# The score shifts of an attention and mixture-of-experts block: high part on ScalarE, low part on VectorE, transposes at the slot's end

## The chip, the cores and the metric

The kernel runs on one core of one Trainium2 chip. The metric is the device time of one execution in microseconds (us): the median of the runs shown. TensorE (PE) multiplies matrices, VectorE (DVE) and ScalarE (ACT) work on elements, GpSimd (POOL) does the same and issues indirect DMAs, SyncE (SP) issues most other DMAs. Every engine works through its own list in order; semaphores order the engines among each other.

## The reference

One transformer block over 16 samples of 256 tokens and 128 features. The part around the change is the attention:

```
h = layernorm(x) * (1 + ca) + sa
q, k, v = rope(h @ WQ.T + bq), rope(h @ WK.T + bk), h @ WV.T + bv      # 16 heads of 8
attn = softmax(causal(q k.T / sqrt(8)));  x = x + ga * ((attn v) @ Wo.T + bo)
h = layernorm(x) * (1 + cb) + sb
x = x + gb * top2_of_8_experts(h)        # gelu(h w_fc + b_fc) w_proj + b_proj
```

## The kernel before

For each sample the kernel computes the scores twice. A first pass finds, for each query and head, the largest score; a second pass computes them transposed (keys on partitions, so that the result can be multiplied with the values as it is) and takes the exponential. The maximum is subtracted in the second pass by the matmul itself: minus the maximum, split in a high part rounded to the matmul's number format and a low part that holds the rest, stands in two extra rows of the query matrix. These are **the shifts**, and they are what the change is about.

The order of all of this is written out by hand. A step `t` is one sample, and each has 12 slots `n` (`UNITS`); every engine's `emit` loops over the slots, and tables say what is done in which slot, for which sample (0: the step's own, 1: the next, -1: the one before). The names used further on, for slot n:

- M n: the score matmul of the first pass and its mask, `scores_for_max(n)` (L1651 and L1653 where n is a multiple of 3, else L1658 and L1660). It waits until VectorE has reduced slot n - 2, as it has two PSUM banks.
- R n: VectorE's reduction of that bank, `maxima_of(n)` (L1422).
- S n: the score matmul of the second pass, `scores` (L1676), and E n: its exponential on ScalarE, `exp` (L930). S n waits for E n-2.
- Four heads make a group g (0 to 3), and a group takes three slots: after R 2, R 5, R 8 and R 11 the maxima of a group are whole.

The way of a group's shifts in the kernel before: in slots 2, 5, 8 and 11 (`SHIFT_AT`), right behind R n, VectorE makes the high part (L1436) and, once that is written, the low part (L1438). In slots 4, 7, 10 and, of the next step, 1 (`USES`, entries `sh0` to `sh3`) TensorE transposes the small array (`shift_turned`, L1686, a pair of transposes), between M n and S n. In the same slot ScalarE, ahead of E n, copies the result out of PSUM (`shift_out`, L945) and issues a small DMA into the query matrix (L948). The first S that needs it comes four slots after the transposes (S 8, S 11, S 2, S 5).

Other work in the slots, by the same tables: slot 4 the residual and its statistics on VectorE, slot 5 (in every other step) the expert choice's `top` (L1167), slot 6 the normalisation z2 (L1036) and the low part of q (`low`, L1380), slot 9 the statistics of a coming sample. On TensorE: slot 8 v and a transpose of z2, slot 9 the router, slot 11 the transposes of the heads (`heads0`, `heads1`, L1720), slot 0 the matmuls for k, slot 2 those for q. `heads0` uses the PSUM bank that `sh2` had before, so it waits for ScalarE's copy of `sh2`. From step 4 on, even steps rank the experts on VectorE ("even sample" below), odd ones sort rows by indirect DMA on GpSimd ("odd sample"). GpSimd also masks half of the exponentials (L756), and in slot 7 scales z2 (L801) as soon as VectorE has written it.

After the last step the experts' tiles follow (from about 350 us on); the change doesn't touch them.

## Time and profile before

| | |
|---|---|
| Median of 3 runs | 525.97 us (524.42 to 527.35) |
| The profiled execution's own time | 526.29 us, its span 524.5 us |
| PE, PEld busy | 452.9 us (86%), 331.4 us (63%) |
| DVE, ACT, POOL busy | 397.7 us (76%), 314.6 us (60%), 333.2 us (64%) |
| Chain that ended last, by engine | PE 43%, DVE 30%, issue 11%, DMA 5%, POOL 5% |

Busy time is the time in which an engine had an instruction under way, waits inside an instruction included. The chain that ended last is followed back from the last instruction: at each step to what released it, or to the instruction ahead of it on its engine. A timeline row gives the start, the length, the engine, the line, the operation, and in brackets how long the engine sat idle ahead of it and what ended that.

### The profile page before, as it was taken

Reading aid. Unit: us, or ns where it says so; the run is one execution under the profiler, and the core shown is the slowest. Engines: PE = TensorE matmul, PEld = TensorE weight load, DVE = VectorE, ACT = ScalarE, POOL = GpSimd, SP = SyncE. Lnnn points to the kernel's source line nnn. Section 1 sums busy time; section 2 is a strip of 40 time slices with the busy share of each in tenths; the row PEclk is TensorE's granted clock in tenths of the full one; section 3 lists DMA queues with packets and bytes.
Section 4 is the critical chain, followed back from the end, with each engine's and each line's share of the span. In section 5 each row is a group of like instructions: output and inputs, shape, how many; then the busy total and the mean of one; then the engine's idle time right before and its main releaser. Section 6 shows DMA issues by size and latency. Waiting matters only on the chain.

```text
span 524.5 us, 12559 instructions
## 1 busy us (share of the span) xinstructions
PE 452.9 (86%) x3543; PEld 331.4 (63%) x3543; DVE 397.7 (76%) x1194; ACT 314.6 (60%) x853; POOL 333.2 (64%) x469
## 2 busy tenths in 40 slices
PE   2568999999989989989989998869999899999940
PEld 2335566556555655656555655549999899999930
DVE  4657898899999999999999989972554754444853
ACT  4274665664655655655654655565777778878730
POOL 3125555655975975975975875882587767645862
PEclk9968999999999999999999999998999999999975
DMA  5146445536646646556557486142223342326623
GB/s 158 61 99 186 132 127 138 155 102 168 178 141 181 162 156 177 158 164 178 142 169 170 136 163 149 55 121 63 66 68 78 93 95 80 98 72 199 191 79 108
DMA packets 77731, 68.40 MB, mean 130 GB/s; under 512 B 10403, under 2 KB 71079, under 8 KB 77664
## 3 DMA queue, kind: packets, MB, share of 16 engines
q1 hardware_dynamic: 71440, 57.42, 40.9%
q0 software_dynamic: 4320, 8.47, 4.9%
q10 hardware_dynamic: 1904, 1.70, 1.0%
q8 instruction: 31, 0.51, 0.4%
q14 instruction: 36, 0.29, 0.2%
HBM read 25.98 MB, written 12.05 MB: 73 GB/s over the span
## 4 chain that ended last, share of the span: by engine, by line
PE 43%; DVE 30%; issue 11%; DMA 5%; POOL 5%; SPq 2%; ACT 1%; DVEq 1%; ACTq 0%; POOLq 0%
PE ps_sc L1599 9%; DVE maxima L1422 9%; PE misc L1749 5%; PE misc L1589 5%; PE ps_pv L1705 4%; PE ps_max L1589 4%; PE ps_sc L1676 3%; PE ps_max L1658 2%; DVE shifts L1436 2%; DVE z L1036 2%; DVE low L1380 2%; PE ps_max L1651 2%; DMA k_diags<-k_stacks 2%; DVE stats L1021 2%; POOL results L746 1%
## 5 line engine op out<-in xcount | busy, mean ns | idle before, releaser
L930 ACT ACTIVATE probs<-ps_sc 128x512 f32<-128x512 f32 x192 | 108.0, 594 | 61.7 <-PE ps_sc L1676 54.5
L1422 DVE TENSOR_REDUCE maxima<-ps_max 128x2 f32<-128x512 f32 (+1 forms) x192 | 130.1, 681 | 16.2 <-PE ps_max L1660 10.8
L1676 PE MATMUL ps_sc<-q_diags,k_stacks 128*128 128x512 f32 x192 | 97.4, 508 | 4.3 <-ACT probs L930 3.3
L746 POOL DMA_INDIRECT results<-after_k,after_e x71 | 71.3, 1004 | 43.8 <-DVE after_k L1119 29.3
L756 POOL TENSOR_SCALAR_AFFINE_SELECT probs<-probs 128x512 f32<-128x512 f32 x128 | 81.5, 644 | 26.6 <-ACT probs L930 25.6
L1599 PE MATMUL ps_sc<-wproj_s,after_k 128*128 x568 | 79.1, 283 | 0.9 <-ACT after_k L856 0.7
L706 POOL DMA_INDIRECT sorted_rows<-rows,slots x64 | 66.1, 1032 | 14.6 <-issue 9.7
L1599 PEld LDWEIGHTS ps_sc<-wproj_s,after_k 128*128 128x128 f32 x568 | 69.7, 193 | 4.9 <-issue 1.8
L1658 PE MATMUL ps_max<-k_diags,q_stacks 128*128 128x512 f32 x128 | 61.1, 478 | 2.3 <-DVE maxima L1422 1.9
L945 ACT ACTIVATE shift_t<-misc 8x256 fp32r<-8x256 f32 x64 | 23.8, 373 | 57.4 <-PE misc L1686 56.8
L1112 DVE COPY after_k<-wfc_s 128x644 f32 x71 | 38.5, 545 | 26.0 <-issue 25.8
L1119 DVE SCALAR_TENSOR_TENSOR after_k<-ps_sc,after_e,after_k 128x128 f32<-128x128 f32 x71 | 24.7, 348 | 42.1 <-PE ps_sc L1599 42.0
L1705 PE MATMUL ps_pv<-probs,v_wides 128*32 128x256 f32 (+1 forms) x1024 | 54.9, 332 | 0.9 <-POOL probs L756 0.9
L765 POOL TENSOR_TENSOR turned_a<-turned_a,turned_b 128x256 f32<-128x256 f32 x32 | 23.9, 747 | 42.9 <-DVE turned_b L1373 42.5
L1705 PEld LDWEIGHTS ps_pv<-probs,v_wides 128*32 128x32 f32 x1024 | 26.7, 109 | 32.6 <-issue 13.9
L856 ACT ACTIVATE after_k<-misc,after_k 128x128 f32<-128x128 f32 x144 | 45.4, 373 | 0.3 <-PE misc L1589 0.3
L1651 PE MATMUL ps_max<-k_diags,q_stacks 128*128 128x512 f32 x64 | 33.1, 517 | 14.3 <-DMA k_diags<-k_stacks 7.9
L856 ACT ACTIVATE after_k<-ps_max,after_k 128x128 f32<-128x128 f32 x140 | 44.1, 373 | 0.0
L1676 PEld LDWEIGHTS ps_sc<-q_diags,k_stacks 128*128 128x128 f32 x192 | 37.8, 197 | 9.3 <-ACT probs L930 8.0
L1749 PE MATMUL misc<-h_t,wqk_s 128*128 128x256 f32 x128 | 38.4, 425 | 5.1 <-DVE turned_b L1373 4.6
L1589 PE MATMUL misc<-x_in,after_k 128*128 128x128 f32 x288 | 39.5, 281 | 2.2 <-DVE after_k L1112 1.8
L862 ACT ACTIVATE x_in<-ps_max 128x128 f32<-128x128 f32 x71 | 19.7, 277 | 35.4 <-PE ps_max L1580 35.3
(179 smaller groups left out, 917.0 us busy)
## 6 DMA issues: line engine op xcount, KB each, us to landing
q_diags<-q_stacks SPq DMA_DIRECT2D x64, 128.0 KB
k_diags<-k_stacks SPq DMA_DIRECT2D x62, 128.0 KB
gate_now<-gate_rows SPq DMA_DIRECT2D x16, 320.0 KB, 4.7
after_e<-sorted_rows SPq DMA_DIRECT2D x71, 65.0 KB, 1.9
k_stacks<-high SPq DMA_DIRECT2D x32, 128.0 KB
q_stacks<-high SPq DMA_DIRECT2D x30, 128.0 KB
x_in<-in_x SPq DMA_DIRECT2D x16, 128.0 KB, 3.4
k_stacks<-low SPq DMA_DIRECT2D x16, 128.0 KB
```

The costliest lines, as they stand in the source:

```text
L706: nc.gpsimd.indirect_dma_start(sorted_dram, bass.IndirectOffsetOnAxis(ap=slots[:, n, k:k + 1], axis=0), rows[:, FOUR * (p % 2) + n, :], No ...
L746: nc.gpsimd.indirect_dma_start(result_dram, bass.IndirectOffsetOnAxis(ap=row_in[m % RING][:, D + 1:D + 2].bitcast(U32), axis=0), y_out[m % ...
L756: nc.gpsimd.affine_select(four, four, [[0, 4], [1, P]], ALU.is_ge, 0.0, base=0, channel_multiplier=-1).then_inc(S["causal_done"], 1)
L856: nc.scalar.activation(act[m % 2][:, hc, :], up_bank[m % 2][:, hc * P:(hc + 1) * P], ACT.Gelu_apprx_tanh, bias=staged[m % 3][:, HID + hc:H ...
L930: nc.scalar.activation(probs[:, g % 2, c], ps_sc[u % 2][:], ACT.Exp, scale=SCALE).then_inc(S["exp_done"], 1)
L1422: nc.vector.tensor_reduce(to, of, AX, ALU.max).then_inc(S["max_done"], 1)
L1589: last = nc.tensor.matmul(up_bank[m % 2][:, hc * P:(hc + 1) * P], staged[m % 3][:, hc * P:(hc + 1) * P], row_t[m % 2], start=True, stop=True)
L1599: last = nc.tensor.matmul(y_bank(m)[:, 0:D], act[m % 2][:, hc, :], wproj_s[:, bass.ds(e, 1), hc, :].rearrange("p o d -> p (o d)"), start=( ...
L1658: nc.tensor.matmul(bank[:], q[:, g, P:T], ks[:, g, w:w + 2, :].rearrange("p w k -> p (w k)"), start=True, stop=False, skip_group_check=True)
L1676: last = nc.tensor.matmul(ps_sc[u % 2][:].rearrange("p (w q) -> p w q", w=4), k_stack[(s.t + d) % 3][:, g, keys * P:(keys + 1) * P], q_dia ...
L1705: last = nc.tensor.matmul(ps_pv[ROWS * w:ROWS * (w + 1), a * P:T], vw[:, a, 4 * g + w, :], both[:, w] if a == 0 else later[:, w, :], start ...
L1749: last = nc.tensor.matmul(bank[:, n * T:(n + 1) * T], wqk_s[:, 2 * n + c, :], h_t[(s.t + 1) % 2][:], start=True, stop=True)
```

## The change

The high part goes from VectorE to ScalarE (a copy with scale -1, `shift_high`), at the head of slots 3, 6, 9 and, of the next step, 0, where it waits for the maxima; the low part stays on VectorE (`shift_low`) but moves to the end of these slots, where it waits for the high part. TensorE's transposes keep their slots (4, 7, 10, 1) but stand at the slot's end, behind S n, and in slot 1 behind the transposes of `attnT`. ScalarE copies them out, and issues the DMA, at the head of the slot after.

```diff
--- before.py
+++ after.py
@@ -121,7 +121,7 @@
 
 USES = {
     0: [('kr', 1)],
-    1: [('sh3', -1), ('attnT', -2)],
+    1: [('attnT', -2), ('sh3', -1)],
     2: [('qr', 1)],
     3: [('wo', -2)],
     4: [('sh0', 0)],
@@ -171,7 +171,7 @@
 
 PV_AT = {0: (0, -1), 3: (1, -1), 6: (2, -1), 9: (3, -1)}
 HEADS_OUT_AT = {1: (0, -1), 4: (1, -1), 7: (2, -1), 10: (3, -1)}
-SHIFT_AT = {2: 0, 5: 1, 8: 2, 11: 3}
+SHIFT_AT = {3: (0, 0), 6: (1, 0), 9: (2, 0), 0: (3, -1)}
 SELECT_AT = {9: (0, 0, 0), 10: (0, 1, 0), 0: (1, 0, -1), 1: (1, 1, -1), 3: (2, 0, -1), 4: (2, 1, -1), 6: (3, 0, -1), 7: (3, 1, -1)}
 
 
@@ -935,6 +935,18 @@
                     s.wait(act_e, S["heads_tr"], d - 1, 2, 2)
                     nc.scalar.activation(heads_t[:, g, :], ps_pv[:, 0:T], ACT.Copy).then_inc(S["heads_done"], 1)
 
+                def shift_high(g, d):
+                    s.wait(act_e, S["max_done"], d, UNITS, 3 * g + 3)
+
+                    if g >= 2:
+                        s.wait(act_e, S["shift_tr"], d, 4, g - 1)
+                    else:
+                        s.wait(act_e, S["shift_tr"], d - 1, 4, g + 3)
+                    if s.t == 0 and g == 0:
+                        act_e.wait_ge(S["cleared"], 13)
+                    v = shifts[:, g % 2, :, 0:8].rearrange("p a (f w) -> p a f w", f=2)
+                    nc.scalar.activation(v[:, :, 0], maxima[:, :, 4 * g:4 * g + 4], ACT.Copy, scale=-1.0).then_inc(S["shift_high"], 1)
+
                 def shift_out(g, d):
                     s.wait(act_e, S["shift_tr"], d, 4, g + 1)
 
@@ -972,13 +984,15 @@
                                              bias=m[:, 2:3], scale=m[:, 3:4]).then_inc(S["h2_done"], 1)
 
                 for n in range(UNITS):
+                    for name, d in USES.get(n - 1, []):
+                        if name[:2] == "sh" and s.has(d):
+                            take_out(name, d)
+                    if n in SHIFT_AT and s.has(SHIFT_AT[n][1]):
+                        shift_high(*SHIFT_AT[n])
                     if n in (3, 5) and s.has(1):
                         high_part(1 if n == 3 else 0)
                     if n in HEADS_OUT_AT and s.has(HEADS_OUT_AT[n][1]):
                         heads_out(*HEADS_OUT_AT[n])
-                    for name, d in USES.get(n, []):
-                        if name[:2] == "sh" and s.has(d):
-                            take_out(name, d)
                     for name, d in USES.get(n - 1, []):
                         if name == "z2T" and s.has(d):
                             take_out(name, d)
@@ -1421,20 +1435,11 @@
                         to, of = maxima[:, 1, at:at + 2], ps_max[m % 2][:].rearrange("p (w k) -> p w k", w=2)
                     nc.vector.tensor_reduce(to, of, AX, ALU.max).then_inc(S["max_done"], 1)
 
-                def shift(g):
-
-                    s.wait(dve, S["max_done"], 0, UNITS, 3 * g + 3)
-
-                    if g >= 2:
-                        s.wait(dve, S["shift_tr"], 0, 4, g - 1)
-                    else:
-                        s.wait(dve, S["shift_tr"], -1, 4, g + 3)
-                    if s.t == 0 and g == 0:
-                        dve.wait_ge(S["cleared"], 13)
+                def shift_low(g, d):
+
+                    s.wait(dve, S["shift_high"], d, 4, g + 1)
                     m = maxima[:, :, 4 * g:4 * g + 4]
                     v = shifts[:, g % 2, :, 0:8].rearrange("p a (f w) -> p a f w", f=2)
-                    nc.vector.tensor_scalar(v[:, :, 0], m, -1.0, None, ALU.mult).then_inc(S["shift_high"], 1)
-                    s.wait(dve, S["shift_high"], 0, 4, g + 1)
                     nc.vector.scalar_tensor_tensor(out=v[:, :, 1], in0=m, scalar=-1.0, in1=v[:, :, 0].bitcast(F32),
                                                    op0=ALU.mult, op1=ALU.subtract).then_inc(S["shifts_done"], 1)
 
@@ -1443,8 +1448,6 @@
                         low_part(1)
                     if s.has(0):
                         maxima_of(n)
-                        if n in SHIFT_AT:
-                            shift(SHIFT_AT[n])
                     if n == 0 and s.t == -1:
                         s.slot_wait(dve, x_loaded, 2)
                         statistics(s, 2, x_in[s.t % 2], stats, moments, var_eps, "stats_done", "moments_done", "eps_done", "rstd_done")
@@ -1511,6 +1514,8 @@
                     if n == 0 and s.has(-2):
                         divide(0)
                         divide(1)
+                    if n in SHIFT_AT and s.has(SHIFT_AT[n][1]):
+                        shift_low(*SHIFT_AT[n])
                     if s.t == B and n == STAGE_AT:
                         first_tile()
                     m = tile_of_slot(s.t, n)
@@ -1782,16 +1787,13 @@
                         gates()
                     if s.has(0):
                         scores_for_max(n)
-                    for name, d in USES.get(n, []):
-                        if name[:2] == "sh" and s.has(d):
-                            fill(name, d)
                     u, d = exp_unit(n)
                     if s.has(d):
                         scores(u, d)
                     if n in PV_AT and s.has(PV_AT[n][1]):
                         weigh(*PV_AT[n])
                     for name, d in USES.get(n, []):
-                        if name[:2] != "sh" and s.has(d):
+                        if s.has(d):
                             fill(name, d)
                     m = tile_of_slot(s.t, n)
                     if m == -1:
```

On TensorE, slots 7 and 8 of a step (`misc<-ident_s,shifts` are the shifts' transposes, `ps_max` M n, `ps_sc` S n). Before:

```order
L1658 MATMUL ps_max<-k_diags,q_stacks 128x512 [waits max_done]
L1660 MATMUL ps_max<-mask_b,ident_b 128x2x128
L1686 MATMUL misc<-ident_s,shifts 128x128 [waits shift_out,shifts_done]
L1686 MATMUL misc<-ident_s,shifts 128x128
L1676 MATMUL ps_sc<-q_diags,k_stacks 128x512 [waits exp_done]
L1658 MATMUL ps_max<-k_diags,q_stacks 128x512 [waits max_done]
L1660 MATMUL ps_max<-mask_b,ident_b 128x2x128
L1676 MATMUL ps_sc<-q_diags,k_stacks 128x512 [waits exp_done,shift_in0]
L1754 MATMUL misc<-wqkv_s,h_t 128x128 [waits ht_done]
```

Now:

```order
L1663 MATMUL ps_max<-k_diags,q_stacks 128x512 [waits max_done]
L1665 MATMUL ps_max<-mask_b,ident_b 128x2x128
L1681 MATMUL ps_sc<-q_diags,k_stacks 128x512 [waits exp_done]
L1691 MATMUL misc<-ident_s,shifts 128x128 [waits shift_out,shifts_done]
L1691 MATMUL misc<-ident_s,shifts 128x128
L1663 MATMUL ps_max<-k_diags,q_stacks 128x512 [waits max_done]
L1665 MATMUL ps_max<-mask_b,ident_b 128x2x128
L1681 MATMUL ps_sc<-q_diags,k_stacks 128x512 [waits exp_done,shift_in0]
L1759 MATMUL misc<-wqkv_s,h_t 128x128 [waits ht_done]
```

The pair with the wait for `shifts_done` now stands behind S 7 instead of ahead of it, and directly ahead of M 8.

On VectorE, slots 5 to 8 of a step (`maxima<-ps_max` is R n, `z` is z2). Before:

```order
L1422 TENSOR_REDUCE maxima<-ps_max 128x2 [waits max_mm]
L1436 TENSOR_SCALAR shifts<-maxima 128x2x4 [waits shift_tr,max_done]
L1438 SCALAR_TENSOR_TENSOR shifts<-maxima,shifts 128x2x4 [waits shift_high]
L1422 TENSOR_REDUCE maxima<-ps_max 128x4 [waits max_mm]
L1036 TENSOR_SCALAR z<-x,moments,rstd 128x128 [waits row_scaled,z2_tr,rstd2_done]
L1036 TENSOR_SCALAR z<-x,moments,rstd 128x128
L1380 TENSOR_TENSOR low<-turned_a,high 128x256 [waits high_done]
L1422 TENSOR_REDUCE maxima<-ps_max 128x2 [waits max_mm] x2
L1436 TENSOR_SCALAR shifts<-maxima 128x2x4 [waits shift_tr,max_done]
```

Now:

```order
L1436 TENSOR_REDUCE maxima<-ps_max 128x2 [waits max_mm]
L1436 TENSOR_REDUCE maxima<-ps_max 128x4 [waits max_mm]
L1050 TENSOR_SCALAR z<-x,moments,rstd 128x128 [waits row_scaled,z2_tr,rstd2_done]
L1050 TENSOR_SCALAR z<-x,moments,rstd 128x128
L1394 TENSOR_TENSOR low<-turned_a,high 128x256 [waits high_done]
L1443 SCALAR_TENSOR_TENSOR shifts<-maxima,shifts 128x2x4 [waits shift_high]
L1436 TENSOR_REDUCE maxima<-ps_max 128x2 [waits max_mm] x2
```

The high part is gone from behind R 5; the low part now comes behind z2 and `low` of slot 6, ahead of R 7.

On ScalarE, slots 10 and 11 (`heads_t` of group 3, the `sh2` copy `shift_t` and its DMA, and the exponentials `probs`). Before:

```order
L936 ACTIVATE heads_t<-ps_pv 128x256 [waits heads_tr,pv_mm]
L945 ACTIVATE shift_t<-misc 8x256 [waits shift_in0,shift_tr]
L948 DMA q_diags<-shift_t 2x4x256 [waits q_spread,shift_out]
L930 ACTIVATE probs<-ps_sc 128x512 [waits score_mm]
L930 ACTIVATE probs<-ps_sc 128x512 [waits pv_mm,score_mm]
```

Now:

```order
L936 ACTIVATE heads_t<-ps_pv 128x256 [waits heads_tr,pv_mm]
L930 ACTIVATE probs<-ps_sc 128x512 [waits score_mm]
L957 ACTIVATE shift_t<-misc 8x256 [waits shift_in0,shift_tr]
L960 DMA q_diags<-shift_t 2x4x256 [waits q_spread,shift_out]
L930 ACTIVATE probs<-ps_sc 128x512 [waits pv_mm,score_mm]
```

The copy of `sh2` and its DMA are moved from ahead of E 10 to behind it.

## Rows read from the trace of the kernel before

**Rows 1.** Busy time of the engines in two stretches of 20 us (windows view)

```profile
190.00:210.00 20.00, 17.58 (x140) 10.62 (x139) 19.31 (x71) 10.97 (x26) 11.10 (x19) 1.00 0.54 150
210.00:230.00 20.00, 19.23 (x151) 12.26 (x152) 19.16 (x50) 11.63 (x26) 18.31 (x27) 1.00 0.63 178
```

**Rows 2.** TensorE, even sample: start us, us, engine, line (timeline)

```profile
189.02 0.48 PE L1658 MATMUL ps_max<-k_diags,q_stacks 128*128 128x512 f32 x1
...
195.50 0.49 PE L1658 MATMUL ps_max<-k_diags,q_stacks 128*128 128x512 f32 x1 [0.19 <-DVE maxima L1422]
...
199.65 0.19 PE L1567 MATMUL misc<-chosen,strict 128*128 128x40 bf16 x1 [0.41 <-DVE chosen L1191]
...
202.13 0.63 PE L1720 MATMUL misc<-ident_s,heads_t 128*128 128x128 f32 x4 [0.25 <-DVE logits L1502]
```

**Rows 3.** TensorE, odd sample (timeline)

```profile
210.30 0.48 PE L1658 MATMUL ps_max<-k_diags,q_stacks 128*128 128x512 f32 x1
...
215.01 0.40 PE L1658 MATMUL ps_max<-k_diags,q_stacks 128*128 128x512 f32 x1
...
215.29 0.48 PE L1676 MATMUL ps_sc<-q_diags,k_stacks 128*128 128x512 f32 x1
...
216.76 0.51 PE L1651 MATMUL ps_max<-k_diags,q_stacks 128*128 128x512 f32 x1 [0.33 <-DVE maxima L1422]
...
218.93 0.48 PE L1658 MATMUL ps_max<-k_diags,q_stacks 128*128 128x512 f32 x1
...
219.37 0.38 PE L1686 MATMUL misc<-ident_s,shifts 128*128 128x128 f32 x2
...
219.51 0.48 PE L1676 MATMUL ps_sc<-q_diags,k_stacks 128*128 128x512 f32 x1
...
220.42 1.12 PE L1720 MATMUL misc<-ident_s,heads_t 128*128 128x128 f32 x8
```

**Rows 4.** VectorE, slot 4 of the odd sample (timeline)

```profile
210.94 0.69 DVE L1422 TENSOR_REDUCE maxima<-ps_max 128x2 f32<-128x512 f32 x1 [0.22 <-PE ps_max L1660]
```

**Rows 5.** VectorE's two shift operations, ns min/median/max (view of the tile shifts)

```profile
L1436 DVE TENSOR_SCALAR shifts<-maxima x64: 170/209/1153, 35.4 to 340.6; 128x8 fp32r<-128x8 f32 x64
L1438 DVE SCALAR_TENSOR_TENSOR shifts<-maxima,shifts x64: 166/169/691, 35.6 to 340.8; 128x8 fp32r<-128x8 f32 x64
```

**Rows 6.** VectorE in the even sample, slots 4 to 7 (timeline)

```profile
189.68 1.52 DVE L1380 TENSOR_TENSOR low<-turned_a,high 128x256 fp32r<-128x256 f32 x1
...
191.12 0.68 DVE L1422 TENSOR_REDUCE maxima<-ps_max 128x2 f32<-128x512 f32 x1
...
193.05 0.68 DVE L1422 TENSOR_REDUCE maxima<-ps_max 128x2 f32<-128x512 f32 x1
...
194.50 0.36 DVE L1167 MAX8 top<-logits 128x8 f32<-128x8 f32 x4
...
194.78 0.67 DVE L1422 TENSOR_REDUCE maxima<-ps_max 128x4 f32<-128x512 f32 x1
...
195.37 0.59 DVE L1036 TENSOR_SCALAR z<-x,moments,rstd 128x128 f32<-128x128 f32 x2
...
196.21 0.68 DVE L1422 TENSOR_REDUCE maxima<-ps_max 128x2 f32<-128x512 f32 x1
```

**Rows 7.** GpSimd, even and odd sample (timeline)

```profile
189.00 1.22 POOL L756 TENSOR_SCALAR_AFFINE_SELECT probs<-probs 128x512 f32<-128x512 f32 x2
...
196.04 0.84 POOL L801 TENSOR_TENSOR rows<-z,gate_now 128x256 f32<-128x256 f32 x1 [0.90 <-DVE z L1036]
...
215.03 0.65 POOL L756 TENSOR_SCALAR_AFFINE_SELECT probs<-probs 128x512 f32<-128x512 f32 x1
```

**Rows 8.** ScalarE's operations, busy us, mean ns of one (groups by line)

```profile
L930 ACT ACTIVATE probs<-ps_sc 128x512 f32<-128x512 f32 x192 | 108.0, 594 | 61.7 <-PE ps_sc L1676 54.5 <-ACT shift_t L945 5.6 <-DMA q_diags<-q_stacks 0.7
...
L945 ACT ACTIVATE shift_t<-misc 8x256 fp32r<-8x256 f32 x64 | 23.8, 373 | 57.4 <-PE misc L1686 56.8
...
L910 ACT ACTIVATE gap_exp<-gap 128x4 f32<-128x4 f32 x6 | 1.2, 205 | 2.6 <-DVE gap L1177 2.6
```


## The prediction

> **What bounds the kernel now.** I read the windows first, since the page's shares are means over stages. In the middle of the attention VectorE is busy 19.31 and 19.16 of 20 us, TensorE 17.58 and 19.23, ScalarE about 11 [rows 1]: two engines are at their limit, and which of them ends last changes with the sample. Then the timelines. From M 4 of an even sample (189.02) to M 4 of the odd one (210.30) it is 21.28 us [rows 2, 3]. In the even sample VectorE ends last: TensorE waits for it at M 8 (0.19), ahead of the ranking (0.41) and between the heads (0.25) [rows 2]. In the odd sample TensorE is hardly ever idle; of its waits the reader sees one, 0.33 at M 9 [rows 3], and VectorE's R 4 waits 0.22 for TensorE [rows 4]. The page's chain says the same in sum: PE 43%, DVE 30%. So work taken off VectorE can pay in even samples, and any wait added to TensorE costs at once in odd ones.
>
> The first steps without ranking (up to t = 3) run like odd ones. I count 6 even samples (t = 4 to 14), 5 odd ones (t = 5 to 13) and 2 early ones (t = 2, 3, the first with a z2).
>
> **What is removed.** 64 high parts leave VectorE. One takes 0.209 us at the median, the low part 0.169 [rows 5]. The means are larger, as some take up to 1.15 and 0.69: VectorE also waits inside operations. The `low` of slot 4 shows it: 1.52 us, in an even sample where GpSimd has two selects under way when it starts (189.00, 1.22 long) [rows 6, 7]. Such a wait may only move to the operation behind, so I don't count it as gained.
>
> **What is added on ScalarE.** Four operations of 8 elements per sample; the nearest row is a 4-element one, 0.205 us [rows 8], so 0.8 us in 20 on an engine busy for 11 [rows 1]. The wait for R at the head of the slot holds E n and what is behind it, but S n+2 is the first to want E n. Its cover is ScalarE's idle time; if that were gone, up to 0.8 us a sample would show. I cost it at nothing.
>
> **What is moved.** Two moves reach TensorE.
>
> First, the pair of transposes waits for the low part, which VectorE now makes at the end of slots 3, 6, 9 and 0. M 8 stands right behind the pair of slot 7, so M 8 can't start before VectorE has done all of slot 6. Take the odd sample. Before, M 4 to M 8 took 215.01 - 210.30 = 4.71 us [rows 3]. Now the way leads over VectorE: M 4 to R 4 0.64 [rows 3, 4]; R 4 to R 5 1.93; R 5 and R 6 0.59 each (the step from 194.78 to 195.37); z2 and `low` 0.84 (195.37 to 196.21) [rows 6]; low part 0.17 [rows 5]; pair 0.14 (219.37 to 219.51) [rows 3]. Sum 4.90: **+0.19**.
>
> Second, `heads0` needs ScalarE's copy of `sh2`, which now comes after E 10 instead of ahead of it. M 10 to `heads0` took 220.42 - 218.93 = 1.49. Now: M to S 0.28 (215.01 to 215.29), S 10 itself 0.48 [rows 3], E 10 0.59, copy 0.37 [rows 8]: 1.72, **+0.23**. Against it stands the 0.33 that TensorE waited at M 9, which goes as TensorE itself comes later. From M 8 to `heads0`: **-0.10**. From `heads0` to the next M 4 nothing on the path changes: the pair of slot 1 waits for the same VectorE work as `attnT` ahead of it. Odd sample: +0.09.
>
> The even sample, in the same way. M 4 to M 8 was 195.50 - 189.02 = 6.48 [rows 2]. Now: M 4 to R 4 2.10 (191.12), less what slot 2's shift gives back; then 1.93, R 5 0.59, the `top` 0.28 (194.50 to 194.78), R 6 0.59, z2 and `low` 0.84, low part 0.17, pair 0.14 [rows 3, 5, 6]: 6.64. For slot 2's shift I take 0.3 back, between 0 (GpSimd's operations then hold up z instead) and 1.3 (two operations near their longest, 0.69 each [rows 5]); 0.3 is close to the two medians' 0.38. So 6.34: -0.14. Later the waits of 0.41 and 0.25 go, since VectorE arrives sooner, and `heads0` costs 0.23: -0.43. Even sample: -0.57.
>
> **The price that no row shows: whom the low part meets at its new place.** In slot 6 GpSimd's scaling of z2 starts at 196.04, 0.17 ahead of where the low part would be issued (196.21), and runs to 196.88 [rows 6, 7]. Operations that met GpSimd took up to 0.691 instead of 0.169 us [rows 5], so 0.52 is my price, between 0 and the scaling's whole 0.84. It falls on even and early samples, where GpSimd is free and starts at once. In odd samples it is busy with the sorts; the low part would be issued at 210.30 + 0.64 + 1.93 + 0.59 + 0.59 + 0.84 = 214.89, 0.14 ahead of a select of 0.65 [rows 7]: too close to call, I take half, 0.33. In even samples z2 itself comes 0.86 sooner (194.50 - 193.05 - 0.59), among GpSimd's selects: 0 to 0.65, I take 0.2, as it can slip in between two.
>
> The Trainium skill, "SBUF — State Buffer", section "Who interferes with whom", speaks against this change: a VectorE instruction with two SBUF inputs contends with a GpSimd instruction that reads SBUF, and the second to issue fully blocks, while ScalarE waits for nobody. The 1.52 us of `low` agrees with it in kind. The high part leaves this contention; the low part takes it along. By the rule the wait is the scaling's whole length, and the sum below would be 2.6 us higher.
>
> **Sum.** Even: -0.57 + 0.52 + 0.2 = +0.15, six times 0.9. Odd: 0.09 + 0.33 = +0.42, five times 2.1. Early: 0.09 + 0.52 = +0.61, twice 1.2. Together +4.2 us on the profiled execution's 526.29: 530.5. That execution stands 0.3 above the median of the runs, so against the median I say **530.2**. Lower bound: no meeting with GpSimd (six times -0.57, seven times 0.09: -2.8), and 1.3 given back in slot 2 instead of 0.3 (-6.0 more): 517.2. Upper bound: even 1.22 (nothing given back, 0.84, 0.65), odd 0.74, early 0.93: +12.9, 538.9.
>
> **Rivals.**
> 1. VectorE's release counts in full in even samples: faster. The place is slots 2 to 11 of these samples, where VectorE ends last. A shift now costs up to 0.86 there (slot 5, as above); without the low part's 0.17 four of them are at most 2.8, and at the high part's median of 0.209 at least 0.8. Taking 1.3, six times: -7.8, about 518. For it: VectorE's 19.31 of 20, and TensorE's 2.4 us of idle time in the same stretch [rows 1]. Against it: the low part of slot 6 now stands between z2 and TensorE's M 8, and half the idle time becomes that wait. It decides by the low part's length in slot 6: at 0.2 us the even samples get shorter, at 0.7 they don't.
> 2. The moves cancel: no meeting with GpSimd, little given back; -2.8, 523.5, up to the point where half of the meetings occur, 527.
> 3. The whole-length block of the skill's rule, worked out from the scaling's row: each low part of slot 6 waits 0.84 in even and early samples, and odd ones meet the select in full (0.65): even 0.47, odd 0.74, early 0.93, so +8.4, 534.7.
> 4. That the change doesn't do what it says is not likely: the order of each engine's list shows both moves.
>
> **How the numbers follow.** A measurement here can tell about 0.5%, 2.6 us. Forecast (527 to 534): 0.44; rival 1: 0.26; rival 2: 0.18; rival 3: 0.12. Cases of both signs matter, so the forecast's own range is 527 to 534; the range of all, 518.5 to 537.5, leaves out the ends of rivals 1 and 3. Faster by over 0.5% is rival 1, 0.26. Slower is rival 3 and the forecast above 528.6 (0.32): 0.44. The rest is 0.30.
>
> **What would show it.** Right: VectorE without high parts and less busy; TensorE idle ahead of the pair in slot 7, put down to the low part; idle ahead of `heads0`, put down to the copy; the slot-6 low part at 0.5 to 0.7 us beside the scaling; odd samples a little longer than before, even ones unchanged. Wrong: even samples shorter by over 1 us (rival 1), TensorE not waiting at the pair, low parts all at 0.17, or S waiting for the shifts' DMA, which I took to land in time.

## The result, and the profile after

The change makes the kernel slower: 532.51 us median against 525.30 (10 runs each; 530.38 to 535.34 against 523.98 to 527.35), a ratio of 1.0142, 95% interval 1.0118 to 1.0167. The forecast was 530.2, slower by more than 0.5% being the likeliest of three sides at 0.44. The profiled execution took 531.47 us, its span is 529.7 (before: 524.5).

The page of the changed kernel, busy time of each engine and the chain that ended last, by engine:

```profile
PE 443.8 (84%) x3543; PEld 328.1 (62%) x3543; DVE 374.9 (71%) x1130; ACT 319.9 (60%) x917; POOL 336.2 (63%) x469
...
PE 47%; DVE 20%; issue 10%; SPq 8%; POOL 5%; DMA 5%; ACT 2%; DVEq 1%; ACTq 0%; POOLq 0%
```

VectorE did what it was to do: 374.9 us instead of 397.7, and 20% of the chain instead of 30%. The time went the other way. The windows of an even sample (235 to 255) and an odd one (215 to 235), answering to [rows 1], with the same columns (length, then PE, PEld, DVE, ACT, POOL, granted clock, DMA share, GB/s):

```profile
235.00:255.00 20.00, 16.87 (x137) 10.67 (x140) 17.75 (x65) 11.19 (x29) 10.77 (x18) 1.00 0.54 150
215.00:235.00 20.00, 18.05 (x146) 11.36 (x145) 17.03 (x45) 11.66 (x29) 18.33 (x27) 1.00 0.60 176
```

Neither engine is full any more: TensorE 18.05 where it had 19.23 in the odd sample, VectorE 17.03 where it had 19.16. VectorE waits for TensorE's M and TensorE for VectorE's low part. The view of the tile `shifts` names the place, and it answers to [rows 5] (L948 is ScalarE's high part, L1443 VectorE's low part; the last line is the idle time ahead of operations on the tile, us and times):

```profile
L948 ACT ACTIVATE shifts<-maxima x64: 190/200/212, 34.1 to 348.4; 128x8 fp32r<-128x8 f32 x64
L1443 DVE SCALAR_TENSOR_TENSOR shifts<-maxima,shifts x64: 148/156/1331, 36.3 to 349.7; 128x8 fp32r<-128x8 f32 x64
...
  DVE shifts L1443: 63.7, 47
```

63.7 us of idle time in 47 places end with the low part. The figure adds TensorE's two queues, which mostly wait at the same place: 28.1 us in 21 places ahead of matmuls and 35.6 us in 26 ahead of weight loads, so 28.1 is the time to hold against the loss. In the kernel before the same line reads 4.8 us in 12 places, 1.8 of it ahead of matmuls. The sums over both queues are given for the experiments too. Now the odd sample whose M 4 is at 214.91, TensorE first, answering to [rows 3]:

```profile
214.91 0.48 PE L1663 MATMUL ps_max<-k_diags,q_stacks 128*128 128x512 f32 x1
...
218.68 0.48 PE L1681 MATMUL ps_sc<-q_diags,k_stacks 128*128 128x512 f32 x1
220.61 0.44 PE L1691 MATMUL misc<-ident_s,shifts 128*128 128x128 f32 x2 [1.45 <-DVE shifts L1443]
220.80 0.48 PE L1663 MATMUL ps_max<-k_diags,q_stacks 128*128 128x512 f32 x1
...
226.06 1.06 PE L1725 MATMUL misc<-ident_s,heads_t 128*128 128x128 f32 x8
```

The same stretch of VectorE, from R 4 to the low part of slot 6:

```profile
215.55 0.69 DVE L1436 TENSOR_REDUCE maxima<-ps_max 128x2 f32<-128x512 f32 x1
...
217.56 1.28 DVE L1436 TENSOR_REDUCE maxima<-ps_max 128x2 f32<-128x512 f32 x2
218.76 0.95 DVE L1050 TENSOR_SCALAR z<-x,moments,rstd 128x128 f32<-128x128 f32 x2
219.63 0.41 DVE L1394 TENSOR_TENSOR low<-turned_a,high 128x256 fp32r<-128x256 f32 x1
219.97 0.59 DVE L1443 SCALAR_TENSOR_TENSOR shifts<-maxima,shifts 128x8 fp32r<-128x8 f32 x1
```

TensorE has issued S 7 at 218.68 and then stands for 1.45 us until VectorE has been through R 6, z2, `low` and the low part, which is 0.59 long here instead of 0.16. It ends at 220.56, a select of GpSimd at 220.53:

```profile
219.71 0.82 POOL L756 TENSOR_SCALAR_AFFINE_SELECT probs<-probs 128x512 f32<-128x512 f32 x1
```

The even sample that follows (M 4 at 234.67), TensorE, answering to [rows 2]:

```profile
234.67 0.48 PE L1663 MATMUL ps_max<-k_diags,q_stacks 128*128 128x512 f32 x1
...
241.63 0.44 PE L1691 MATMUL misc<-ident_s,shifts 128*128 128x128 f32 x2 [1.84 <-DVE shifts L1443]
241.82 0.48 PE L1663 MATMUL ps_max<-k_diags,q_stacks 128*128 128x512 f32 x1
...
247.19 1.07 PE L1725 MATMUL misc<-ident_s,heads_t 128*128 128x128 f32 x8 [0.22 <-ACT shift_t L957]
```

Its VectorE rows, answering to [rows 6], and GpSimd's, answering to [rows 7]:

```profile
234.68 1.33 DVE L1443 SCALAR_TENSOR_TENSOR shifts<-maxima,shifts 128x8 fp32r<-128x8 f32 x1
235.93 0.41 DVE L1394 TENSOR_TENSOR low<-turned_a,high 128x256 fp32r<-128x256 f32 x1
236.26 0.68 DVE L1436 TENSOR_REDUCE maxima<-ps_max 128x2 f32<-128x512 f32 x1
...
239.66 0.98 DVE L1050 TENSOR_SCALAR z<-x,moments,rstd 128x128 f32<-128x128 f32 x2
...
240.90 0.68 DVE L1443 SCALAR_TENSOR_TENSOR shifts<-maxima,shifts 128x8 fp32r<-128x8 f32 x1
```

```profile
234.05 1.23 POOL L756 TENSOR_SCALAR_AFFINE_SELECT probs<-probs 128x512 f32<-128x512 f32 x2
235.24 0.73 POOL L765 TENSOR_TENSOR turned_a<-turned_a,turned_b 128x256 f32<-128x256 f32 x1
...
240.72 0.83 POOL L801 TENSOR_TENSOR rows<-z,gate_now 128x256 f32<-128x256 f32 x1 [0.42 <-DVE z L1050]
```

In slot 6 the low part takes 0.68 beside the scaling. In slot 3 the meeting has only changed its victim: before, `low` waited behind two selects and the sum that follows them on GpSimd (1.52 [rows 6]); now the low part stands in front of it and waits (1.33), and `low` takes 0.41. That is so in the even samples from t = 8 on (1.05 in the first of them); at t = 4 and 6 the low part of slot 3 takes 0.16.

From one sample's `kr` matmuls (those for k, in slot 0) to the next, sample by sample, the two profiled executions differ so: two early samples +1.14 and +0.83; even ones (t = 4 to 12) +0.39, -1.10, -0.40, -0.17, -0.02; odd ones (t = 5 to 13) +2.55, +0.77, +0.78, +0.52, +0.81; the one ahead of them +0.56. Up to the last `kr` that is +6.7; some 1.5 of it is given back at the two ends of the program, as the span grew by 5.2.

### The profile page after: what moved, and what is told of

Same layout as the page of the kernel before. It is cut to its first block, busy times and chain, and to the rows that moved or that the text cites. A ratio compares the mean times of both kernels' runs of the same rounds, so it can differ in the third digit from the quotient of the medians.

```text
span 529.7 us, 12559 instructions
## 1 busy us (share of the span) xinstructions
PE 443.8 (84%) x3543; PEld 328.1 (62%) x3543; DVE 374.9 (71%) x1130; ACT 319.9 (60%) x917; POOL 336.2 (63%) x469
## 4 chain that ended last, share of the span: by engine, by line
PE 47%; DVE 20%; issue 10%; SPq 8%; POOL 5%; DMA 5%; ACT 2%; DVEq 1%; ACTq 0%; POOLq 0%
PE ps_sc L1604 9%; PE misc L1754 7%; PE ps_pv L1710 5%; PE misc L1594 5%; DVE maxima L1436 4%; SPq L557 4%; PE ps_max L1594 4%; PE misc L1725 3%; PE ps_sc L1681 3%; DVE z L1050 2%; SPq L571 2%; PE ps_max L1663 2%; PE ps_max L1656 2%; PE ps_max L1658 2%; DVE turned_a L1387 2%
## 5 line engine op out<-in xcount | busy, mean ns | idle before, releaser
L930 ACT ACTIVATE probs<-ps_sc 128x512 f32<-128x512 f32 x192 | 114.3, 596 | 95.0 <-PE ps_sc L1681 85.1
L1681 PE MATMUL ps_sc<-q_diags,k_stacks 128*128 128x512 f32 x192 | 99.6, 521 | 1.6 <-DMA q_diags<-shift_t 1.4
L1663 PE MATMUL ps_max<-k_diags,q_stacks 128*128 128x512 f32 x128 | 64.3, 503 | 1.2 <-DVE maxima L1436 0.6
L1710 PE MATMUL ps_pv<-probs,v_wides 128*32 128x256 f32 (+1 forms) x1024 | 56.1, 337 | 1.0 <-POOL probs L756 1.0
L1691 PE MATMUL misc<-ident_s,shifts 128*128 128x128 f32 x128 | 26.1, 286 | 28.1 <-DVE shifts L1443 28.1
L1710 PEld LDWEIGHTS ps_pv<-probs,v_wides 128*32 128x32 f32 x1024 | 27.1, 110 | 34.9 <-issue 19.4
L1681 PEld LDWEIGHTS ps_sc<-q_diags,k_stacks 128*128 128x128 f32 x192 | 39.2, 205 | 3.0 <-DMA q_diags<-shift_t 1.6
L1656 PE MATMUL ps_max<-k_diags,q_stacks 128*128 128x512 f32 x64 | 32.8, 513 | 8.1 <-DMA k_diags<-k_stacks 8.1
```

What stands on the lines that cost most here:

```text
L930: nc.scalar.activation(probs[:, g % 2, c], ps_sc[u % 2][:], ACT.Exp, scale=SCALE).then_inc(S["exp_done"], 1)
L1663: nc.tensor.matmul(bank[:], q[:, g, P:T], ks[:, g, w:w + 2, :].rearrange("p w k -> p (w k)"), start=True, stop=False, skip_group_check=True)
L1681: last = nc.tensor.matmul(ps_sc[u % 2][:].rearrange("p (w q) -> p w q", w=4), k_stack[(s.t + d) % 3][:, g, keys * P:(keys + 1) * P], q_dia ...
L1710: last = nc.tensor.matmul(ps_pv[ROWS * w:ROWS * (w + 1), a * P:T], vw[:, a, 4 * g + w, :], both[:, w] if a == 0 else later[:, w, :], start ...
```

## The experiments

Theory A: the low part at the end of slot 6 puts all of VectorE's work of that slot ahead of TensorE's pair and of M 8 behind it. Rival B: ScalarE's high part costs. Rival C: VectorE meeting GpSimd costs. Rival D: the transposes at the end of the slot and the later copies cost. All but the change itself (10 runs, as above) were timed in five rounds beside the kernel before, 6 or 12 runs each; ratios are to that.

| kernel | us | ratio, 95% interval |
|---|---|---|
| the change | 532.51 | 1.0142 (1.0118 to 1.0167) |
| e1_low_behind_R | 525.43 | 0.9987 (0.9957 to 1.0017) |
| e2_only_slot6 | 523.51 | 0.9947 (0.9921 to 0.9973) |
| e3_only_transposes | 525.40 | 0.9975 (0.9947 to 1.0003) |
| e4_both_on_vector_at_end | 544.08 | 1.0321 (1.0269 to 1.0372) |
| e5_only_high_moved | 525.03 | 0.9993 (0.9962 to 1.0025) |
| e6_heads_banks | 532.31 | 1.0126 (1.0086 to 1.0166) |
| e7_scaling_later | 528.98 | 1.0052 (1.0016 to 1.0087) |
| e8_slot6_and_heads_banks | 523.48 | 0.9966 (0.9944 to 0.9987) |
| e9_slot6_and_sort_later | 534.59 | 1.0167 (1.0126 to 1.0208) |
| e12_slot3_at_end | 522.79 | 0.9963 (0.9938 to 0.9988) |
| e13_fill_before_pair | 531.79 | 1.0115 (1.0089 to 1.0141) |

**e1_low_behind_R**: the low part right behind R of its slot, in all four places.

```diff
                     if s.has(0):
                         maxima_of(n)
+                    if n in SHIFT_AT and s.has(SHIFT_AT[n][1]):
+                        shift_low(*SHIFT_AT[n])
...
-                    if n in SHIFT_AT and s.has(SHIFT_AT[n][1]):
-                        shift_low(*SHIFT_AT[n])
```

> One edit of the changed kernel: VectorE makes the low part directly behind R of its slot (3, 6, 9, 0) instead of at the slot's end; high part, transposes and copies stay as the change puts them. Theory A (the low part at the end of the slot makes TensorE's pair, and M 8 behind it, wait for everything VectorE does in slot 6): the idle time ahead of the transposes put down to the low part falls from 63.7 us to under 15, M 4 to M 8 of an odd sample falls from 5.89 to about 4.8, and the time falls by 6 to 10 us to 522 to 527. Rival B (ScalarE's high part comes too late or makes ScalarE late): VectorE now waits for the high part right behind R, the low part is followed by idle time of VectorE, and the time is 532 or more. Rival C (what costs is VectorE meeting GpSimd in slot 6, wherever it does): z2 and low then take the meeting over, 530 to 533. Rival D (the transposes at the slot's end and the later copies cost, heads0 above all): 529 to 532.

525.43: the whole loss is gone, and the idle time put down to the low part is 6.3 us in 15 places. M 4 to M 8 of the odd samples from t = 7 on takes 4.27, under the 4.71 of the kernel before. VectorE waits for ScalarE's high part twice, 0.6 us in all. B and D keep both of their causes in this kernel, and the loss is not there; nor does z2 or `low` take the meeting over at the price that C gives here (530 to 533).

**e2_only_slot6**: the same for slot 6 alone.

```diff
                     if s.has(0):
                         maxima_of(n)
+                    if n == 6 and s.has(0):
+                        shift_low(1, 0)
...
-                    if n in SHIFT_AT and s.has(SHIFT_AT[n][1]):
+                    if n != 6 and n in SHIFT_AT and s.has(SHIFT_AT[n][1]):
                         shift_low(*SHIFT_AT[n])
```

> One edit of the changed kernel: only group 1's low part (slot 6) is made directly behind R 6; those of slots 3, 9 and 0 stay at the end of the slot. Theory A in its narrow form (slot 6, where z2 and low stand in front, carries the loss): within 1.5 us of e1_low_behind_R, 523 to 528. If the four places share the loss: half way or less, 528 to 531.

523.51. The low part's place in slot 6 alone carries the loss, and this version is faster than both kernels: M 4 to M 8 of an odd sample takes 4.26 (changed kernel 5.89). Its slot 6 on VectorE, in an even sample: the low part is short there, and z2 and `low` come behind it.

```profile
193.56 0.68 DVE L1436 TENSOR_REDUCE maxima<-ps_max 128x4 f32<-128x512 f32 x1
194.15 0.16 DVE L1443 SCALAR_TENSOR_TENSOR shifts<-maxima,shifts 128x8 fp32r<-128x8 f32 x1
194.22 0.93 DVE L1050 TENSOR_SCALAR z<-x,moments,rstd 128x128 f32<-128x128 f32 x2
195.06 0.41 DVE L1394 TENSOR_TENSOR low<-turned_a,high 128x256 fp32r<-128x256 f32 x1
```

An even sample (t = 6 to 12) now takes 20.0 to 20.6 us (21.2 to 21.3 before), an odd one 19.25 to 19.4 (18.98 to 19.24 before). In the odd one TensorE waits for something new, GpSimd's select, in slot 9:

```profile
217.06 0.86 PE L1712 MATMUL ps_pv<-probs,v_wides 128*32 128x256 f32 x16 [0.73 <-POOL probs L756]
```

**e3_only_transposes**: the kernel before, with the pair moved to the end of its slot and its copy to the head of the next; both parts stay on VectorE behind R of slots 2, 5, 8 and 11.

```diff
-    1: [('sh3', -1), ('attnT', -2)],
+    1: [('attnT', -2), ('sh3', -1)],
...
-                    for name, d in USES.get(n, []):
-                        if name[:2] == "sh" and s.has(d):
-                            fill(name, d)
...
-                        if name[:2] != "sh" and s.has(d):
+                        if s.has(d):
                             fill(name, d)
...
+                    for name, d in USES.get(n - 1, []):
+                        if name[:2] == "sh" and s.has(d):
+                            take_out(name, d)
                     if n in (3, 5) and s.has(1):
```

> One edit of the kernel before: only the transposes of the shifts move to the end of their slot, and their copies to the head of the next one; both parts stay on VectorE behind R of slots 2, 5, 8 and 11. Theory A: this alone costs only the wait for the copy at heads0, at most 0.23 in each of 13 samples, so 524 to 528. Rival D (this move is the loss): 529 to 533.

525.40, no difference that these runs can tell: D falls. The move of the transposes by itself is not the loss.

**e4_both_on_vector_at_end**: the changed kernel with the high part given back to VectorE, ahead of the low part at the slot's end.

```diff
-                    s.wait(dve, S["shift_high"], d, 4, g + 1)
+                    s.wait(dve, S["max_done"], d, UNITS, 3 * g + 3)
...
+                    nc.vector.tensor_scalar(v[:, :, 0], m, -1.0, None, ALU.mult).then_inc(S["shift_high"], 1)
+                    s.wait(dve, S["shift_high"], d, 4, g + 1)
...
-                    if n in SHIFT_AT and s.has(SHIFT_AT[n][1]):
-                        shift_high(*SHIFT_AT[n])
```

> One edit of the changed kernel: the high part is given back to VectorE, directly ahead of the low part at the end of slots 3, 6, 9 and 0; ScalarE makes none. Theory A: VectorE's work at the slot's end is longer by 0.2 for each shift, and all of it stands ahead of the pair in slot 7, so 13 times 0.2 or more on top of the changed kernel: 533 to 538. Rival B (the high part on ScalarE costs): back to 525 to 529.

544.08. B falls: without ScalarE's part it is not faster but 11.6 us slower still. That is well above A's range too, whose price was 13 times 0.2. The idle time ahead of the transposes is 74.6 us in 57 places, and the last section tells of a further piece of the time.

**e5_only_high_moved**: the kernel before, with the high part on ScalarE and the low part behind R of slots 3, 6, 9 and 0; it is e1_low_behind_R with the pair and the copy back in their old places.

```diff
+                    for name, d in USES.get(n, []):
+                        if name[:2] == "sh" and s.has(d):
+                            fill(name, d)
                     u, d = exp_unit(n)
                     if s.has(d):
                         scores(u, d)
```

> The kernel before with one part of the change alone: ScalarE makes the high part at the head of slots 3, 6, 9 and 0, VectorE the low part directly behind R of these slots; transposes and copies stay at the slot's head and ahead of E, as in the kernel before. Theory A (the loss came from the low part's place at the slot's end, and ScalarE's 0.2 us is hidden): odd samples at about 19.0 as before, since heads0 waits for no copy, even ones at 20.0 to 20.7 as in the two kernels with an early low part, so 521 to 525. Rival B (ScalarE pays for the high part: E comes later, S waits for E): odd samples 19.3 or more and 526 or more. Rival E (the transposes, now at the slot's head again, wait for the low part of the slot before and hold up S): idle time ahead of the transposes above 10 us, 526 to 530.

525.03, ratio 0.9993: at the edge of A's number, under B's and E's, and no gain. The idle time ahead of the transposes is 7.3 us, under E's 10. VectorE is relieved (370.8 us busy, from 397.7), even samples fall to between 20.35 and 21.14, but odd ones rise to between 19.15 and 20.0. In the odd sample at 203.65 TensorE waits 0.49 in slot 9 for GpSimd's select, M 9 to M 10 takes 2.89 instead of 2.17. In that sample this is where VectorE's saving ends.

**e6_heads_banks**: the changed kernel with the banks of the heads exchanged.

```diff
-        'router': 1, 'sh2': 0, 'heads0': 0, 'heads1': 1}
+        'router': 1, 'sh2': 0, 'heads0': 1, 'heads1': 0}
```

> One edit of the changed kernel: heads0 and heads1 swap their banks, so that it is heads1 that goes into the bank of the shift of slot 10, and heads0 no longer waits for ScalarE's copy. If that wait costs what its record says, 0.2 each in 11 samples: 2.3 us less, 530 to 531. If the time is set elsewhere in the sample (theory A: VectorE's slot 6, with TensorE catching up or not): within 1 us of the changed kernel, 531.5 to 533.

532.31, the changed kernel's time. Odd samples do fall from 19.76 to about 19.5, as the wait's price says; the even ones give it back, three of them with a lower granted clock (last section).

**e7_scaling_later**: the changed kernel with GpSimd's two operations on z2 in slot 9.

```diff
-                    if n == NORMALISE_AT + 1 and s.has(-2):
+                    if n == NORMALISE_AT + 3 and s.has(-2):
                         gate = gate_now[s.t % 2]
```

> One edit of the changed kernel: GpSimd's two operations on z2 (scaling and adding, L801 and L804) move from slot 7 to slot 9, so that the low part of slot 6 cannot meet them. Rival C (the meeting in slot 6 is the loss): the low part of slot 6 falls from 0.6 or 0.68 to under 0.2 in even samples, M 4 to M 8 there from 7.15 to 6.6, and the time to 527 to 529. Theory A (the queue of all VectorE's work ahead of the low part is the loss, the meeting only a part of it): at most 0.5 us in 8 samples, so 528.5 to 531.5, and the idle time ahead of the transposes stays over 50 us. If the low part meets a select or the other operations of GpSimd in place of the scaling: no change.

528.98, within A's number and C's (527 to 529) alike, so the median doesn't decide between them. The low part of slot 6 takes 0.15 in even and most early samples and still 0.59 in odd ones, where it meets the select; the idle time ahead of the transposes is still 55.9 us. In the even sample that began at 229.77, 19.83 long against 21.12, M 7 to M 8 is shorter by 0.35; the larger piece, 0.77, lies at M 4 to M 5, where the low part of slot 3 takes 0.19 and no longer 1.33, while that of slot 9 now takes 0.66. So the meetings moved in several slots, and the run doesn't isolate slot 6's. Its 12 runs lie far apart, and the time goes with the granted clock, taken as a mean over the run: 523.81 and 523.89 at 0.968 and 0.969, but 529.53 to 530.99 at 0.952 to 0.955. The changed kernel took 530.38 and 531.34 at 0.966. So at a like clock this version, in which z2 and `low` still stand ahead of the low part, gives back 3 us or more, up to the whole loss. The samples of its profile that saw no fall of the clock say which part: even ones (19.82 to 19.84) are shorter than in the changed kernel and, but for t = 4, than in e2_only_slot6, while odd ones (19.74 to 19.76) are as long as in the changed kernel. In even samples, then, the work ahead of the low part costs nothing by itself, and what the change loses there to e2_only_slot6 goes with the meetings in slots 3 and 6; in odd ones the whole loss stays. Its slot 6:

```profile
239.94 1.15 DVE L1050 TENSOR_SCALAR z<-x,moments,rstd 128x128 f32<-128x128 f32 x2
241.01 0.41 DVE L1394 TENSOR_TENSOR low<-turned_a,high 128x256 fp32r<-128x256 f32 x1
241.34 0.15 DVE L1443 SCALAR_TENSOR_TENSOR shifts<-maxima,shifts 128x8 fp32r<-128x8 f32 x1
```

**e8_slot6_and_heads_banks** is e2_only_slot6 with the edit of e6_heads_banks.

> The kernel of e2_only_slot6 with the exchange of e6_heads_banks: heads0 no longer waits for the copy of the shift of slot 10. If the copy's place costs what the odd samples of e6_heads_banks showed (19.49 in place of 19.75): odd samples fall from 19.25 to 19.0, the time by 1.3 to 3 us, to 520.5 to 522. If the next thing late in an odd sample (VectorE's or GpSimd's work ahead of the first slots of the next sample) takes it up: within 1 us of e2_only_slot6.

523.48, the same as e2_only_slot6. Later odd samples fall to 19.13, the even ones rise to between 20.1 and 21.2.

**e9_slot6_and_sort_later** is e2_only_slot6 with one of GpSimd's sorting transfers a slot later.

```diff
-SORT_AT = {2: (0, 0), 3: (0, 1), 5: (0, 2), 6: (0, 3), 9: (1, 0), 11: (1, 1)}
+SORT_AT = {2: (0, 0), 3: (0, 1), 5: (0, 2), 7: (0, 3), 9: (1, 0), 11: (1, 1)}
```

> The kernel of e2_only_slot6 with one more edit: GpSimd's fourth sorting transfer of a pair moves from slot 6 to slot 7, behind the select of slot 7. In e2_only_slot6 an odd sample takes 19.25, and TensorE waits 0.73 in slot 9 for that select. If GpSimd is now what bounds the odd samples: that wait goes, odd samples fall to 18.6 to 18.9, and the time falls by 2 to 3.5 us to 520 to 521.5. If VectorE or the heads bound them as well: within 1 us of e2_only_slot6.

534.59, 11 us slower than e2_only_slot6, against both expectations. In the odd sample looked at the wait of slot 9 is gone, as foreseen, but odd samples rose to between 20.4 and 20.7, some 7 of the 11 us. GpSimd's two selects now follow each other without the transfer between them, and VectorE's `low`, issued 0.05 ahead of them, ends only after both:

```profile
217.91 1.23 POOL L756 TENSOR_SCALAR_AFFINE_SELECT probs<-probs 128x512 f32<-128x512 f32 x2
```

```profile
217.86 1.56 DVE L1394 TENSOR_TENSOR low<-turned_a,high 128x256 fp32r<-128x256 f32 x1
```

**e12_slot3_at_end** is e1_low_behind_R with the low part of slot 3 at the slot's end again.

```diff
+                    if n != 3 and n in SHIFT_AT and s.has(SHIFT_AT[n][1]):
+                        shift_low(*SHIFT_AT[n])
...
+                    if n == 3 and n in SHIFT_AT and s.has(SHIFT_AT[n][1]):
+                        shift_low(*SHIFT_AT[n])
```

> The kernel of e1_low_behind_R with one edit: the low part of slot 3 stays at the end of its slot, those of slots 6, 9 and 0 directly behind R. In e1_low_behind_R VectorE met GpSimd twice in slots 3 and 4 of an even sample (shift 0.55, low of q 1.51), in e2_only_slot6 once as long (shift 1.04, low 0.41). If this order against GpSimd's selects is what sets the two kernels apart: even samples near 20.05 instead of 20.69, and the time within 1 us of e2_only_slot6's, 522.5 to 524.5. If it is the low parts of slots 9 and 0: as e1_low_behind_R, 525 to 526.

522.79, with even samples at 19.9 to 20.05: the order in slot 3 is what sets e1_low_behind_R and e2_only_slot6 apart. First e1_low_behind_R, slots 3 and 4 of an even sample, then the same of e2_only_slot6:

```profile
190.75 0.55 DVE L1443 SCALAR_TENSOR_TENSOR shifts<-maxima,shifts 128x8 fp32r<-128x8 f32 x1
...
192.01 1.51 DVE L1394 TENSOR_TENSOR low<-turned_a,high 128x256 fp32r<-128x256 f32 x1
```

```profile
189.45 1.04 DVE L1443 SCALAR_TENSOR_TENSOR shifts<-maxima,shifts 128x8 fp32r<-128x8 f32 x1
190.42 0.41 DVE L1394 TENSOR_TENSOR low<-turned_a,high 128x256 fp32r<-128x256 f32 x1
```

Early, the low part ends with one operation of GpSimd (at 191.30, an indirect transfer at 191.29) and `low` waits for the next ones, 2.06 in all for the two; at the slot's end they wait once, 1.45.

**e13_fill_before_pair**: TensorE fills a part of its wait in slot 7.

```diff
+                    if g == 1:
+                        bank = take(f"sh{g}", s)
+                        for a in range(4 * TILES):
+                            nc.tensor.transpose(bank[:, a % TILES * P:(a % TILES + 1) * P], ident_s[:], ident_s[:])
                     s.wait(pe, S["shifts_done"], d, 4, g + 1)
...
```

> One edit of the changed kernel: in slot 7 TensorE makes eight transposes of the identity into the shifts' bank ahead of the wait for the low part (about 1.1 us of extra work in a wait of 1.4 to 1.8, overwritten by the pair that follows; nothing of the result is left out). Theory K (the stretches at half the granted clock, which the changed kernel and its relatives that wait at the pair show in the middle of the program, come from TensorE standing idle there): no such stretch after the first 60 us, and the time falls by 1 to 4 us to 528.5 to 531.5. If they come from elsewhere: the stretches stay, and the time is that of the changed kernel or up to 2 us more.

531.79: just above K's range, and its interval overlaps the changed kernel's; the stretches of half clock are gone, the time is not. The last section reads it.

## Why the prediction came out as it did

**Bounds and counts.** Right: work taken off VectorE paid in even samples, a wait added to TensorE cost in odd ones. The forecast's +4.2 came from +0.75 in even samples t = 4 to 12, +2.1 in odd and +1.2 in early ones (the rest is t = 14, beyond the last `kr`). Measured to the last `kr`: -1.3, +5.4 and +2.0, and +0.6 in the sample ahead of them. So the sum was short, and two classes were off in opposite directions. The step itself was 7.2 us where 4.2 was forecast. That 530.2 lies only 2.3 us from 532.51 is in part luck: -2.0 in even samples makes up for much of the +3.3 in odd ones, and of the latter 1.8 comes from t = 5, where the granted clock fell (last section), for which the forecast had no term.

**Odd samples, the step that failed.** M 4 to M 8 was forecast as 4.90 and 0.33, 5.23; it took 5.89. Step by step, forecast and rows of 214.91 on: M 4 to R 4 0.64 and 0.64; R 4 to R 5 1.93 and 2.01; R 5 and R 6 1.18 and 1.20; z2 and `low` **0.84 and 1.21**; low part 0.50 (with half a select) and 0.59; on to M 8 0.14 and 0.24. The term that was mis-sized is z2 and `low`: 0.84 was read from an even sample [rows 6], and in odd ones z2 itself takes longer. The kernel before shows it in its own odd sample, a row that the prediction didn't read (GpSimd is in a transfer and a select at that time, 213.98 to 215.68; that they are the reason was not tried apart):

```profile
214.52 1.24 DVE L1036 TENSOR_SCALAR z<-x,moments,rstd 128x128 f32<-128x128 f32 x2
```

There it cost TensorE only the 0.33 at M 9 [rows 3]; the change put it on the path to M 8. Of the 0.66 that M 4 to M 8 took over the forecast, 0.37 lies here, the rest in steps of 0.1 or less. Behind M 8 the forecast held: M 8 to `heads0` 5.26 (forecast 5.31). From `heads0` to the next M 4 it took 8.61 where 8.87 was taken as unchanged.

**Even samples.** M 4 to M 8 was forecast as 6.34 + 0.52 + 0.2 = 7.06 and took 7.15. The parts differ more: slot 2's shift gave back 0.51, not 0.3 (M 4 to R 4 1.59 instead of 2.10), and z2 took 0.98, 0.39 more than before, not 0.2 more. From M 8 to M 0 it took 6.19, before 7.01: -0.82 where -0.43 was forecast. A sample of 21.12 (before 21.28), -0.16 in place of +0.15.

**The meeting in slot 6.** The price of 0.52 was right in its size: 0.68 instead of 0.16 in even samples. It was wrong in its count, as odd samples meet the select every time (0.59), not half the time. Rival 3, the scaling's whole length, was too dear: the scaling of 240.72 had run for 0.18 when the low part was issued at 240.90, and the low part ended with it (241.55 and 241.58). The Trainium skill, "SBUF — State Buffer", "Who interferes with whom", has the second to issue fully blocked, the first holding what they share for its whole instruction; the rows agree. That the second then waits for the first's whole length was the prediction's step: the wait is what is left of it. e7_scaling_later shortened M 7 to M 8 of an even sample by 0.35 when it took this meeting out.

**Rival 1** had the right point of decision: it said that at 0.2 us of the low part in slot 6 even samples get shorter and at 0.7 they don't. With 0.68 (the changed kernel) they changed by +0.39 to -1.10, by -0.26 in the mean; with 0.16 (e2_only_slot6) they fell by 0.5 to 1.25. Its 518 was too low, since odd samples rose to 19.25 even there.

**`heads0`** waits for the copy 0.2 in 11 samples, as forecast (0.23). No run shows it deciding: e3_only_transposes stays level with the kernel before and e8_slot6_and_heads_banks with e2_only_slot6; e6_heads_banks is level with the changed kernel, but with more of the low clock. **ScalarE's high part** at nothing: right as far as the runs show, 0.20 each as taken from the 0.205. TensorE's two queues wait for E 1.5 us in the whole program (11.3 before), and 12.0 in e5_only_high_moved, where the low part doesn't hold TensorE up. **The shifts' DMA** in time: right but for 1.4 us ahead of one S.

**What would show it.** Shown: VectorE less busy, TensorE idle ahead of the slot-7 pair and of `heads0`, the low part at 0.5 to 0.7 us, odd samples longer (0.8 each, not a little). Even samples were not unchanged: 0.39 longer at t = 4, then 0.02 to 1.1 shorter, one of them by over 1 us.

## What to carry to other kernels

A result that another engine waits for should be issued ahead of work in the same slot for which nobody waits: moving one 0.16 us operation ahead of z2 and `low` turned a kernel 1.4% slower into one 0.5% faster. When a step gets a new place in an engine's list, price everything that now stands between it and its reader from a row of the same kind of sample, since the same operation took 0.59 in one and 1.24 in the next. Read what bounds the other half of the samples before counting relief: here, in odd samples, TensorE then waited for GpSimd's select of slot 9.

## What the runs showed of the hardware that was not expected

**The granted clock fell in mid-program.** The windows of the changed kernel, in an odd sample and in a later one:

```profile
138.00:142.00 4.00, 3.56 (x14) 2.86 (x14) 1.67 (x3) 1.74 (x5) 3.73 (x7) 0.57 0.67 181
322.00:326.00 4.00, 3.51 (x14) 2.69 (x14) 2.71 (x15) 1.72 (x5) 2.15 (x4) 0.61 0.57 140
```

0.50 of the full clock is the 1.2 GHz level, and most of these 4 us ran at it. The two falls follow TensorE's waits of 1.46 ahead of the pair at 138.44 and of 1.85 ahead of the one at 322.49. Most such waits are followed by none, the 1.84 ahead of 241.63 among them. The sample of 138.44 took 21.53 instead of 19.76, the +2.55 above. The kernel before and e1, e2, e3, e5, e8, e9 and e12 show one such stretch between 40 and 340 us, in the first of the samples; the changed kernel, e4, e6 and e7, which all wait at the pair of slot 7, show two to four more each. The same windows of e13_fill_before_pair, where the filler cuts that wait to 0.59:

```profile
138.00:142.00 4.00, 3.41 (x33) 2.11 (x31) 3.04 (x8) 2.48 (x7) 3.73 (x5) 1.00 0.64 170
322.00:326.00 4.00, 3.69 (x39) 2.63 (x40) 3.30 (x18) 2.40 (x7) 2.26 (x5) 1.00 0.68 175
```

So the idle time there goes with the fall; each kernel's falls are read from one profiled execution. What the fall costs stays open. The sample of 21.53 became 19.90, but the next rose from 20.19 to 21.02, and the time moved by 0.7 us, inside its interval. The runs of three kernels suggest that it is more than nothing: the changed kernel took 530.38 at a mean clock of 0.966 and 535.34 at 0.953, e4 539.13 at 0.966 and 547.09 at 0.941, and e7 was told above. In the six runs of e6 (0.948 to 0.956) the time doesn't follow the clock. In e4 four such stretches lie in samples of 21.6 to 22.9 us whose neighbours of the same kind take 19.9 to 20.9; this is a further piece of its loss.

**GpSimd's operations in a row can hold VectorE through the row.** Beside two selects without a gap, an operation of 0.41 took 1.56 (e9_slot6_and_sort_later), one of 0.16 took 1.33 (the changed kernel, 234.68), to the end of two selects and of the sum behind them (235.24 + 0.73 = 235.97). Not always: in e2_only_slot6 the low part of 189.45, shown above, ended at 190.49 with the two selects, and it was the sum that took longer, 1.00 instead of 0.73:

```profile
189.22 1.22 POOL L756 TENSOR_SCALAR_AFFINE_SELECT probs<-probs 128x512 f32<-128x512 f32 x2
...
190.41 1.00 POOL L765 TENSOR_TENSOR turned_a<-turned_a,turned_b 128x256 f32<-128x256 f32 x1
```

With a transfer of 1.0 us between the selects, 0.18 behind the first, the wait ended at the first: the low part of 219.97 in the changed kernel ended at 220.56, the select of 219.71 at 220.53. In e9_slot6_and_sort_later the odd samples' `low` met two selects without such a gap; whether all of its 11 us come from that was not tried apart.
